# Maxima subtracted on GpSimd in eight units, and weighted values computed in column tiles with the transposed weights moving

**Trace summary.** How to read it: one execution, slowest core, us unless ns; L and a number is a source line. 1 busy time by engine, 2 the same in 40 slices (tenths; PEclk the granted TensorE clock), 3 DMA queues, 4 the chain that set the end, 5 groups by cost and what they waited for, 6 DMA issues and landing times. The chain is left out here.

```text
span 2932.6 us, 63537 instructions
## 1 busy us (share of the span) xinstructions
PE 2580.1 (88%) x17943; PEld 1570.5 (54%) x17943; DVE 2220.2 (76%) x6591; ACT 2331.3 (79%) x4575; POOL 576.6 (20%) x436
## 2 busy tenths in 40 slices
PE   2999999999999934765669999999999999999997
PEld 1777777777777823652434444444444444444443
DVE  3667767777677657777558888888888888888887
ACT  1778877788788825332779999999999999999997
POOL 2222232222322200113421111111111111111114
PEclk7778978889788855988789999999999999999999
DMA  2000000000000010000011111111111111211113
GB/s 76 13 14 19 11 11 11 16 16 11 11 12 19 2 42 1 0 29 1 0 30 53 47 43 58 43 52 49 43 58 43 52 49 43 58 43 51 50 43 86
DMA packets 182538, 96.02 MB, mean 33 GB/s; under 512 B 22539, under 2 KB 179291, under 8 KB 182491
## 3 DMA queue, kind: packets, MB, share of 16 engines
q1 hardware_dynamic: 182491, 95.45, 11.6%
HBM read 78.10 MB, written 4.73 MB: 28 GB/s over the span
## 5 line engine op out<-in xcount | busy, mean ns | idle before, releaser
L1904 DVE TENSOR_TENSOR c_Hl<-c_HF,c_Hh 128x512 f16<-128x512 f32 x1028 | 679.7, 688 | 160.6 <-ACT c_Hh L1791 144.6
L1787 ACT ACTIVATE c_HF<-c_H,c_b 128x512 f32<-128x512 f32 x1028 | 710.3, 691 | 67.3 <-PE c_H L1726 44.5
L1791 ACT ACTIVATE c_Hh<-c_H,c_b 128x512 f16<-128x512 f32 x1028 | 705.3, 686 | 0.0
L1842 POOL TENSOR_TENSOR c_EX<-c_euler,c_D 128x16 f32<-128x16 f32 x65 | 188.6, 2901 | 1195.8 <-DVE c_D L1877 1195.8
L1726 PE MATMUL c_H<-c_Ch,SH 128*128 128x512 f16 x1028 | 390.0, 379 | 0.0
L1725 PE MATMUL c_H<-c_Cl,SH 128*128 128x512 f16 x1028 | 390.0, 379 | 0.0
L1724 PE MATMUL c_H<-c_Ch,SH 128*128 128x512 f16 x1028 | 390.0, 379 | 0.0
L1735 PE MATMUL c_Y<-c_Hh,SH 128*128 128x512 f16 x1024 | 388.0, 379 | 1.5 <-DVE c_Hl L1904 1.4
L1737 PE MATMUL c_Y<-c_Hl,SH 128*128 128x512 f16 x1024 | 388.1, 379 | 0.0
L1736 PE MATMUL c_Y<-c_Hh,SH 128*128 128x512 f16 x1024 | 388.1, 379 | 0.0
L554 ACT ACTIVATE a_E<-a_T,a_nm 128x128 f32<-128x128 f32 x1024 | 331.0, 417 | 33.0 <-DVE a_nm L642 30.9
(11 more groups left out here) (290 smaller groups left out, 4298.0 us busy)
## 6 DMA issues: line engine op xcount, KB each, us to landing
c_CWB<-c_rows SPq DMA_DIRECT2D x260, 256.0 KB, 4.1
a_QN<-a_QH SPq DMA_DIRECT2D x128, 32.0 KB, 1.8
a_KN<-a_KH SPq DMA_DIRECT2D x128, 32.0 KB, 1.8
out<-d_O SPq DMA_DIRECT2D x16, 256.0 KB, 2.3
a_QN<-a_QL SPq DMA_DIRECT2D x64, 32.0 KB, 1.8
a_KN<-a_KL SPq DMA_DIRECT2D x64, 32.0 KB, 1.8
CUR<-in_ctx SPq DMA_DIRECT2D x1, 1848.0 KB
c_rows<-c_CWR SPq DMA_DIRECT2D x65, 8.0 KB, 1.3
```

The costliest lines, as they stand in the source:

```text
L1787: act.activation(HF[:, k % 4, :], bH[k % 4][:, :], ACT.Gelu_apprx_tanh, bias=b1[:, g % EXPERTS, f:f + 1], scale=1.0 / WSCALE).then_inc(hf_ ...
L1791: act.activation(Hh[:, g % 2, f, :], bH[k % 4][:, :], ACT.Gelu_apprx_tanh, bias=b1[:, g % EXPERTS, f:f + 1], scale=1.0 / WSCALE).then_inc( ...
L1904: dve.tensor_tensor(Hl[:, g % 2, f, :], HF[:, k % 4, :], Hh[:, g % 2, f, :], ALU.subtract)\
```

**Old kernel.**

| | before |
|---|---|
| time, median of three | 2927.15 us |
| profiled execution | 2934.35 us, span 2932.6 us |
| PE busy | 2580.1 us (88%) |
| PEld busy | 1570.5 us (54%) |
| DVE busy | 2220.2 us (76%) |
| ACT busy | 2331.3 us (79%) |
| POOL busy | 576.6 us (20%) |
| granted TensorE clock, mean | 0.893 |
| L626, split of a bucket tile on VectorE | 256, mean 686 ns |
| L642, row minimum of one head on VectorE | 1024, mean 286 ns, one every 0.21 us |
| L423, transpose of one head on TensorE | 1024, 163.0 us busy |
| L435, weighted values on TensorE, two passes a head | 2048, 279.4 us busy |

**Reference program.**

```python
scores = jnp.einsum('bhqd,bhkd->bhqk', q, k) / scale
...
scores = scores + (c2p + p2c) / scale        # gathered from 64 position buckets
probs = jax.nn.softmax(scores, axis=-1)
ctx = jnp.einsum('bhqk,bhkd->bhqd', probs, v)
ctx = jnp.transpose(ctx, (0, 2, 1, 3)).reshape(B, S, H)
out = ctx @ Wo + bo + hidden_states
```

**Modification.** Two changes are made together. In units 6 to 13 (those whose steps have bucket tiles) GpSimd subtracts the row value from T in place, and ScalarE takes one exponential over all four heads instead of four with a bias. And in all units the values are the stationary tile (padded with zeros to 32 columns, the ones column included), the transposed exponentials move, and the four heads of a unit land in four column tiles, partitions 32h to 32h+31, of the output bank; the result of a sequence is then copied to SBUF by ScalarE, transposed back by four TensorE transposes into one of the two banks of the exponentials, and normalised from there, which puts the output steps one or two steps later.

```diff
--- before.py
+++ after.py
@@ -39,9 +39,11 @@
 TAIL = CHUNKS // 2
 NORM_STEPS = (2, 3, 4, 5, 6, 7, 9)
 C2P_MID, P2C_MID = 47, 17
-CONSTS, TAB, BUILT = 20, 10, 4
+CONSTS, TAB, BUILT = 21, 10, 4
 DVE_CHUNKS = tuple((c, 1) for c in range(1, CHUNKS))
 ACT_CHUNKS = tuple((c, f) for c in range(CHUNKS) for f in range(2) if (c, f) not in DVE_CHUNKS)
+EARLY_MAX = range(6, 14)
+VCOLS = 32
 HALVES = ((0, 0), (0, 1), (1, 0))
 
 
@@ -58,6 +60,24 @@
 def row_x(kind, g, j, b):
 
     return ((kind * NG + g) * 2 + j) * NB + b
+
+
+def bank_slots():
+
+    out = []
+    for w in range(UNITS):
+        out.append(("unit", w))
+        if w >= UPB + 3 and w % UPB == 3:
+            out.append(("out", w // UPB - 1))
+    return out + [("out", NB - 1)]
+
+
+SLOTS = bank_slots()
+
+
+def slot_of(w):
+
+    return SLOTS.index(("unit", w))
 
 
 class Count:
@@ -154,7 +174,8 @@
         AB = sb("AB", [P, S, 2, NG, 2, NB], F16)
         POS = sb("POS", [P, 2, ROWX, S])
         VN = sb("VN", [P, NB, NH, DH])
-        V = sb("V", [P, NB, NH, DH + 1])
+        V = sb("V", [P, NB, NH, VCOLS])
+        OC = sb("OC", [P, UPB, S])
         T = sb("T", [P, 3, HG, S])
         nm = sb("nm", [P, 3, HG])
         E = sb("E", [P, 3, HG, S])
@@ -205,10 +226,13 @@
         gd_ok = Count(sem("gd_ok"), len(DVE_CHUNKS))
         s_ps = Count(sem("s_ps"), UNITS)
         t_ok = Count(sem("t_ok"), UNITS, credit=2)
+        p_ok = Count(sem("p_ok"), len(EARLY_MAX))
         e_ok = Count(sem("e_ok"), UNITS, credit=3)
         et_ps = Count(sem("et_ps"), UNITS, credit=3)
         et_ok = Count(sem("et_ok"), UNITS, credit=2)
         pv = Count(sem("pv"), UNITS, credit=3)
+        oc_ok = Count(sem("oc_ok"), NB, credit=1)
+        oc_ps = Count(sem("oc_ps"), NB, credit=1)
         rs_ok = Count(sem("rs_ok"), NB)
         on_ok = Count(sem("on_ok"), NB, credit=1)
         ot_ps = Count(sem("ot_ps"), NB, credit=2)
@@ -327,6 +351,7 @@
             const(pool.memset(table[96:128, :, :, :, :], 0.0))
             const(pool.memset(QN[96:128, :, :, :], 1.0))
             const(pool.memset(KN[96:128, :, :, :], 1.0))
+            const(pool.memset(V[:, :, :, :], 0.0))
             const(pool.memset(V[:, :, :, DH:DH + 1], 1.0))
             const(pool.memset(half[:, :], -0.5))
             assert n == CONSTS
@@ -335,16 +360,26 @@
             pool.wait_ge(built, BUILT)
             spread_keys(0, 0)
             values_out(0, 0)
-            def powers(i):
-                for n in range(2):
-                    pool.wait_ge(var_ok.sem, var_ok.at(i, n + 1))
-                    pool.tensor_tensor(rstd[:, :], rstd[:, :], half[:, :], ALU.pow).then_inc(rstd_ok.sem, 1)
+            def power(i, n):
+                pool.wait_ge(var_ok.sem, var_ok.at(i, n + 1))
+                pool.tensor_tensor(rstd[:, :], rstd[:, :], half[:, :], ALU.pow).then_inc(rstd_ok.sem, 1)
+
+            def take_max(i, u):
+                hold(pool, spare_pool, t_ok.sem, t_ok.at(i, u + 1))
+                pool.tensor_tensor(T[:, u % 3, :, :], T[:, u % 3, :, :],
+                                   nm[:, u % 3, :].rearrange("p (h a) -> p h a", a=1).to_broadcast([P, HG, S]),
+                                   ALU.subtract).then_inc(p_ok.sem, 1)
 
             def body(i, first=False, last=False):
                 if not last:
                     copy_block(i, 1)
                 if not first:
-                    powers(i - 1)
+                    power(i - 1, 0)
+                for u in range(UNITS):
+                    if u in EARLY_MAX:
+                        take_max(i, u)
+                    if u == NORM_STEPS[5] and not first:
+                        power(i - 1, 1)
                 residuals(i)
                 if not last:
                     spread_keys(i, 1)
@@ -354,7 +389,8 @@
             with pool.Fori(1, NBLK - 1) as i:
                 body(i)
             body(NBLK - 1, last=True)
-            powers(NBLK - 1)
+            for n in range(2):
+                power(NBLK - 1, n)
 
         @block.tensor
         def _(pe):
@@ -418,22 +454,36 @@
 
             def exp_transposes(i, w):
                 pe.wait_ge(e_ok.sem, e_ok.at(i, w + 1))
-                pe.wait_ge(et_ok.sem, et_ok.at(i, w - 1))
+                bank_free(i, slot_of(w))
                 for h in range(HG):
-                    last = pe.transpose(bE[w % 2][:, h * S:(h + 1) * S], E[:, w % 3, h, :], ident[:, :])
+                    last = pe.transpose(bE[slot_of(w) % 2][:, h * S:(h + 1) * S], E[:, w % 3, h, :], ident[:, :])
                 last.then_inc(et_ps.sem, 1)
+
+            def bank_free(i, slot):
+                kind, k = SLOTS[slot - 2]
+                if kind == "unit":
+                    pe.wait_ge(et_ok.sem, et_ok.at(i, k + 1 if slot >= 2 else 0))
+                else:
+                    pe.wait_ge(on_ok.sem, on_ok.at(i, k + 1 if slot >= 2 else 0))
+
+            def out_rows(i, b):
+                slot = SLOTS.index(("out", b))
+                pe.wait_ge(oc_ok.sem, oc_ok.at(i, b + 1))
+                bank_free(i, slot)
+                for g in range(UPB):
+                    last = pe.transpose(bE[slot % 2][:, g * S:(g + 1) * S], OC[:, g, :], ident[:, :])
+                last.then_inc(oc_ps.sem, 1)
 
             def weighted_values(i, w):
                 b, g = w // UPB, w % UPB
                 pe.wait_ge(et_ok.sem, et_ok.at(i, w + 1))
                 if g == 0:
-                    pe.wait_ge(on_ok.sem, on_ok.at(i, b))
+                    pe.wait_ge(oc_ok.sem, oc_ok.at(i, b))
                     if b == 0:
                         pe.wait_ge(v_ok.sem, v_ok.at(i, 1))
                 for h in range(HG):
-                    at = (g * HG + h) * (DH + 1)
-                    last = pe.matmul(bO[:, at:at + DH + 1], ET[:, w % 3, h, :], V[:, b, g * HG + h, :],
-                                     start=True, stop=True)
+                    last = pe.matmul(bO[VCOLS * h:VCOLS * (h + 1), g * S:(g + 1) * S], V[:, b, g * HG + h, :],
+                                     ET[:, w % 3, h, :], start=True, stop=True)
                 last.then_inc(pv.sem, 1)
 
             def out_transpose(i, b, last):
@@ -497,10 +548,12 @@
                     for n in range(2 * (u - 6), 2 * (u - 6) + 2):
                         if 0 <= n < TILES and not last:
                             bucket_tile(i, 1, n)
-                    if u >= 8 and (u - 8) % UPB == 0:
-                        out_transpose(i, (u - 8) // UPB, last)
-                    if u >= 9 and (u - 9) % UPB == 0:
-                        out_project(i, (u - 9) // UPB)
+                    if u >= 9 and (u - 9) % UPB == 0 and u < 9 + UNITS:
+                        out_rows(i, (u - 9) // UPB)
+                    if u >= 10 and (u - 10) % UPB == 0:
+                        out_transpose(i, (u - 10) // UPB, last)
+                    if u >= 11 and (u - 11) % UPB == 0:
+                        out_project(i, (u - 11) // UPB)
                     if u >= UNITS and not last:
                         for c in (2 * (u - UNITS), 2 * (u - UNITS) + 1):
                             position_chunk(i, 1, c)
@@ -545,16 +598,27 @@
             def exp_columns(i, w):
                 act.wait_ge(et_ps.sem, et_ps.at(i, w + 1))
                 act.wait_ge(pv.sem, pv.at(i, w - 2))
-                act.activation(ET[:, w % 3, :, :], bE[w % 2][:, :], ACT.Copy).then_inc(et_ok.sem, 1)
+                act.activation(ET[:, w % 3, :, :], bE[slot_of(w) % 2][:, :], ACT.Copy).then_inc(et_ok.sem, 1)
 
             def exponentials(i, u):
-                act.wait_ge(t_ok.sem, t_ok.at(i, u + 1))
+                if u in EARLY_MAX:
+                    act.wait_ge(p_ok.sem, p_ok.at(i, EARLY_MAX.index(u) + 1))
+                else:
+                    act.wait_ge(t_ok.sem, t_ok.at(i, u + 1))
                 act.wait_ge(et_ps.sem, et_ps.at(i, u - 2))
+                if u in EARLY_MAX:
+                    act.activation(E[:, u % 3, :, :], T[:, u % 3, :, :], ACT.Exp, scale=-1.0).then_inc(e_ok.sem, 1)
+                    return
                 for h in range(HG):
                     last = act.activation(E[:, u % 3, h, :], T[:, u % 3, h, :], ACT.Exp, bias=nm[:, u % 3, h:h + 1],
                                           scale=-1.0)
                 last.then_inc(e_ok.sem, 1)
 
+            def unit_columns(i, b):
+                act.wait_ge(pv.sem, pv.at(i, UPB * (b + 1)))
+                act.wait_ge(oc_ps.sem, oc_ps.at(i, b))
+                act.activation(OC[:, :, :].rearrange("p g s -> p (g s)"), bO[:, :], ACT.Copy).then_inc(oc_ok.sem, 1)
+
             def out_columns(i, b):
                 act.wait_ge(ot_ps.sem, ot_ps.at(i, b + 1))
                 act.wait_ge(w_ps.sem, w_ps.at(i, b - 1))
@@ -586,8 +651,10 @@
                             high_rows(i, 1, n)
                     if u < UNITS:
                         exponentials(i, u)
-                    if u >= 8 and (u - 8) % UPB == 0:
-                        out_columns(i, (u - 8) // UPB)
```

(14 more changed lines are left out.)

**Forecast.** Sixteen blocks of about 69 us make the attention stage, with ACT setting the pace in the bucket stretch; gains of 1.0 + 0.8 + 0.7 = 2.5 us a block, 40 us in all, give 2888 us, range 2835 to 2945.

**After the run.** The edit hardly moved the run time (-0.34%).

The changed kernel takes 2920.38 us, the median of nine runs (2918.24 to 2927.78), against 2931.44 us for the kernel before on the same chips: a ratio of 0.9966, 95% interval 0.9953 to 0.9979. It is faster by about 10 us (11 between the two medians). The forecast had the side right and the time inside its range, but it named 39 us, nearly four times as much.

What follows compares the result with a forecast made beforehand.

Steps and rivals of the forecast that it cites:

- Column tiles overlap: Weighted values of a unit: passes overlap in part, 0.5 us from 0.96 at full clock, 1.1 from 1.88 at low.
- the way to a slower kernel: Column-tile passes do not overlap; transposes and later chain cost 2.5 us a block against 1.0 gained: 2951 us; slower 0.20.
- The output path: Low-clock stretch: two groups of four added transposes, 0.9 us each, and 0.6 us for the output chain ending later.
- The bucket stretch: ACT loses 0.6 us a unit, but the chain through GpSimd passes on only 0.13: about 1 us in eight units.
- The clock was taken as fixed: Low-clock stretch, clock 0.50: four units gain 3.2 us; less added transposes and later output chain, net 0.8 us a block.
- The start of a block: Units 4 and 5, ahead of the bucket steps: 0.7 us more gained a block.
- Sum as forecast: Per block: 1.0 us from the bucket steps, 0.8 from the low-clock stretch, 0.7 from units 4 and 5: 2.5 us.

**Why the prediction was right on the side and wrong on the size.**

**The main cause.** The change made the self-attention's TensorE passes quicker and kept the engine's clock up, and gave nearly all of it back in two waits of its new output path. The forecast was 2888 us, 39 less than the kernel before; the changed kernel took 2920.38 us, some 11 less than the 2931.44 measured beside it. With the kernel before, half the passes of the weighted values and 128 columns moving in each, and no new output path, the kernel took 2824.83 us. With the changed kernel, ScalarE's copy of the output bank moved ahead of the exponential that waits for GpSimd, and the output's transposes moved out of the exponentials' banks, it took 2848.11 (three quarters of the values left out, the same work on TensorE). So the two waits hold 72 us, the last low stretches of the clock included, against a net gain of about 10.

In what follows, the bucket stretch is steps 6 to 13 of a block, in which two bucket tiles a step are made for the next block, and the position steps are steps 16 to 23. All times of stretches are means over 14 blocks.

**Column tiles overlap.** The forecast put a unit's weighted values at 0.5 us from 0.96, and named as the way to a slower kernel that they would not overlap. This step was right. They take 0.43 us, eight passes of 128 columns into 32-column tiles. In the trace the first four passes, one into each tile, start 7 ns after one another, and the next four 0.13 us later; passes of 128 columns through the full width start 0.11 us apart, and four of them took 0.61 us. The Trainium skill, "TensorEngine Tiling (Array Packing)", section Tiling Modes, says that different tiles can load weights and multiply in parallel; by that rule the passes overlap, and this trace agrees.

**The output path was counted as work, not as waits.** The forecast gave it two groups of transposes in the position steps and 0.6 us at the end of a block, and nothing for waiting. This step failed, and it made the forecast too large. It missed that the ring of two banks gets a third user, and that the single output bank is freed by a copy behind the slowest step of the new chain. TensorE waited 1.72 and 1.50 us at these points. The bucket stretch grew by 1.54 us, and the two units after it, of which the forecast said nothing, by 2.11. Column tiles alone, with the old exponentials, took 2956.77 us: slower than before by 0.8%, although TensorE had less to do and its clock was up.

**The bucket stretch.** The forecast found that ScalarE's exponentials get cheaper by 0.6 us a unit and that the chain through GpSimd would let only 0.13 through, 1 us a block. This step failed too. GpSimd's step took 1.04 us, less than the 1.27 assumed, and the one exponential held ScalarE for 0.53. But with GpSimd's step alone the stretch took 19.84 us against 19.82, and the kernel 2926.91 us, no change: the sum had left out VectorE's norm steps of the block before, which stand in the same chain (one of them takes 1.89 us, and GpSimd's steps around it start 4.16 us apart). In the first block, which has none, the stretch was 18.18 us. Beside the column tiles the step was worth more: without it the kernel took 36 us longer, 2956.77 against 2920.38.

**The clock was taken as fixed.** The forecast costed the position steps and the added transposes at the low clock, and expected a net 0.8 us a block there. This failed to the other side: the low clock all but left, and the steps gained 3.49 us. Before, a block spent 21.0 us of 60.5 at clock 0.50; after, 2.9 us of 59.5, and the position steps fell from 18.40 to 14.91 us. Most blocks of the kernel before ran them at the low clock throughout, in 19.6 us. In four blocks the clock fell only 5.5 us into them, and they took 15.4. One of each kind (length, busy time of the engines, the clock as the third number from the end):

```profile
314.60:330.00 15.40, 13.65 (x276) 11.43 (x268) 11.27 (x23) 10.62 (x20) 7.93 (x6) 0.68 0.00 0
615.20:634.77 19.57, 18.05 (x281) 15.67 (x276) 11.40 (x23) 10.65 (x21) 7.36 (x5) 0.50 0.00 0
```

So 5.5 us at the full clock were worth 4.1 us, and the clock is most of this gain; how much the passes themselves gave was not measured. It was not the number of passes: with half of them, at 18 columns, the clock still fell in each block, for 18.9 us of it, and the kernel took 2889.85 us; with 128 columns moving it was low for 2.7 us of a block and the kernel took 2824.83. It was not TensorE's idle time in the new waits either: with both waits shortened a block was at the low clock for 0.3 us. The Trainium skill, "TensorE: Matmul & The Clock Gate", section "Part 1: The HAM clock gate", puts the clock down to how busy the engine has been. The profile's busy time does not tell these runs apart in that way: TensorE shows as busy for 87% of the 14 blocks where the clock fell (699.64 of 807.50 us) and for 85% where it stayed up (640.71 of 750.10), and a modelled busy time at a low clock is partly the low clock itself. For a forecast here the measured runs decide.

**The start of a block**, forecast at 0.7 us gained for units 4 and 5, gained 1.21 (15.06 to 13.85). The 0.7 is itself low by its own terms: two units at 0.96 less 0.5 give 0.9. Part of the gain is the clock again: before, the first 4 us of a block had 3.3 us at clock 0.50 on average, afterwards 0.6.

Sum as forecast: 1.0 + 0.8 + 0.7 = 2.5 us a block. As measured: -1.54 - 2.11 + 3.49 + 1.21 = 1.05 us, from the means over 14 blocks. The waits that were left out and the clock that was taken as fixed pull in opposite ways, so it is partly luck that the time lay inside the range. The forecast also took a block for about 69 us; it takes 60.5, and the self-attention ends after about 1,045 us and not 1,240. No term of the sum uses either.

What stays open: why 128 columns keep the clock up was not taken further, and the 23 us between the kernel with both waits shortened (2848.11) and the one without the new output path (2824.83) were not divided up; four added copies of 0.6 us on ScalarE and 16 transposes a block are in it.

**What to carry to other kernels.**

When a result gets a new stop on its way out, cost the stop by what it blocks: who frees the bank, behind which instruction of that engine's order, and whose turn it takes in a ring of two. A wait behind a wait hides it: here each fix alone gave 22 us and both together 72, so a fix that moves little is no proof that its wait is harmless. Where the granted clock is low in a stretch, a change of what TensorE moves can change the clock, so give the forecast a price at each level.

**What the runs showed of the hardware that was not expected.**

- Between two kernels with the same passes of the weighted values, one moving 18 columns and the other 128, the one that moves more is 65 us faster (2889.85 and 2824.83 us): the granted clock over the 14 blocks is 0.84 in the first and 0.97 in the second.
- Eight fp32 passes of 128 columns into four column tiles took 0.43 us from the first start to the last end, 0.53 us less than eight passes of 9 columns with 128 columns of weights to load (0.96 us), at the full clock in both.
- GpSimd beside VectorE did not slow it: the row minimum took 285 ns after and 286 before, the split of a bucket tile 683 and 686.
